# Rank sums copied out of PSUM by ScalarE before VectorE weights from them

## What was changed

ScalarE copies banks 2 and 3 into a double buffer `sums` in bf16 right after the exponential of the same step. VectorE's weight instruction reads `sums`. TensorE's rank matmuls of a step wait for the copy of the step before, where they waited for its weight.

```diff
@@ -756,6 +756,7 @@
         half = sb("half", [128, HALVES_WIDTH], BF16)
         ex = sb("ex", [128, 2, 2, T])
         w = sb("w", [128, 2, 2, T])
+        sums = sb("sums", [128, 2, 2, T], BF16)
         u_front, u_dense = sb("u_front", [68, T]), sb("u_dense", [68, T])
         h_now = sb("h_now", [128, T])
         rank_front, rank_dense = sb("rank_front", [128, DH, T], BF16), sb("rank_dense", [128, DH, T], BF16)
@@ -803,6 +804,7 @@
         s_piece = [sem(f"c_piece_loaded{i}") for i in range(SLOTS)]
         s_cur = sem("c_row_promoted")
         s_X, s_D, s_ex, s_w, s_main, s_acc = (sem(n) for n in ("d_exponent", "d_rank_sum", "d_exp", "d_weight", "d_product", "d_head_copied"))
+        s_Dc = sem("d_rank_sum_copied")
         s_empty = [sem("c_bank5_emptied"), sem("c_bank6_emptied")]
         s_fs, s_fs2, s_fk = sem("c_score_product"), sem("c_score_product2"), sem("c_scores_used")
         s_fd = sem("c_front_vector_chain")
@@ -1022,7 +1024,7 @@
 
             def ranks(n, p):
                 if not (isinstance(n, int) and n == 0 and p == 0):
-                    pe.wait_ge(s_w, n * STEPS + p)
+                    pe.wait_ge(s_Dc, n * STEPS + p)
                 rank = rank_front if p < AHEAD else rank_dense
                 for j in range(2):
                     last = mm(ps[:, 2 + j, 0:T], pick[:, (p % HALF) * 2 + j, :], rank[:, p // HALF, :])
@@ -1229,6 +1231,12 @@
                     act.wait_ge(s_w, n * STEPS + (p - 1))
                 nc.scalar.activation(ex[:, p % 2, :, :], ps[:, 0:2, 0:T], ACT.Exp).then_inc(s_ex, 1)
 
+            def rank_sums(n, p):
+                act.wait_ge(s_D, n * STEPS + (p + 1))
+                if not (isinstance(n, int) and n == 0 and p < 2):
+                    act.wait_ge(s_w, n * STEPS + (p - 1))
+                nc.scalar.copy(sums[:, p % 2, :, :], ps[:, 2:4, 0:T]).then_inc(s_Dc, 1)
+
             def dense_head(h, n):
                 act.wait_ge(s_main, n * STEPS + HALF * (h + 1) if h >= 0 else n * STEPS)
                 nc.scalar.copy(kvT[:, GH + h % DH, :], ps[:, 4, 0:T]).then_inc(s_acc, 1)
@@ -1280,6 +1288,7 @@
             def step(p, kind, n):
                 if kind != "epilogue":
                     exponentials(n, p)
+                    rank_sums(n, p)
                 if p % HALF == 1 and not (kind == "first" and p == 1) and not (kind == "epilogue" and p > 1):
                     dense_head(p // HALF - 1, n)
                 for m in items(TURN_AT, p, kind):
@@ -1558,9 +1567,9 @@
                         done.then_inc(s_empty[1], 1)
 
             def weight(n, p):
-                dve.wait_ge(s_D, n * STEPS + (p + 1))
+                dve.wait_ge(s_Dc, n * STEPS + (p + 1))
                 dve.wait_ge(s_ex, n * STEPS + (p + 1))
-                nc.vector.scalar_tensor_tensor(w[:, p % 2, :, :], ps[:, 2:4, 0:T], float(K), ex[:, p % 2, :, :],
+                nc.vector.scalar_tensor_tensor(w[:, p % 2, :, :], sums[:, p % 2, :, :], float(K), ex[:, p % 2, :, :],
                                                ALU.is_gt, ALU.mult).then_inc(s_w, 1)
 
             def mask(m, kind, n):
```

## The computation

```
sim = einsum('pbnhd,pkhd->pbnhk', (x @ Wq_pk), pk_keys)   # 2 sides, 64 keys each
scores, idx = top_k(sim, 16)                              # per side
score = scores[0][..., :, None] + scores[1][..., None, :] # 16 x 16 pairs
final_scores, pk_idx = top_k(score, 16)                   # the best 16 pairs
kv = softmax(final_scores);  k = sum(kv * keys_table[ind]);  v = sum(kv * values_table[ind])
sim = q @ k, causal;  attn = softmax(sim);  out = (attn @ v) @ Wo
```

## The kernel as it stood

| what | value |
|---|---|
| median of 3 runs | 5,348.21 us |
| the profiled execution, its time and its span | 5,347.01 us and 5,345.1 us |
| dense section, first to last weight instruction | 1,217.4 to 5,304.5 us |
| busy share of the span | TensorE 78%, VectorE 80%, ScalarE 42%, GpSimd 60% |
| VectorE idle in front of the weight instruction | 513.4 us |
| chain that ended last, by engine | VectorE 44%, issue 17%, TensorE 16% |

### Profiler output for the unedited kernel

One profiled execution on the slowest core, in us unless ns is written; L12 is line 12 of the kernel. 1 busy time (PEld: TensorE's weight loads), 2 busy tenths in 40 slices (PEclk: granted clock), 3 DMA queues, 4 the chain that ended last, 5 costly groups with the idle time before them and its releaser, 6 DMA issues.

```text
span 5345.1 us, 95954 instructions
## 1 busy us (share of the span) xinstructions
PE 4161.9 (78%) x24372; PEld 2588.0 (48%) x24372; DVE 4270.0 (80%) x16637; ACT 2267.6 (42%) x5431; POOL 3191.0 (60%) x3410
## 2 busy tenths in 40 slices
PE   5666666607888888888788888888888888888897
PEld 4444443204455555555455555555555555555565
DVE  4566666598988889798989798979797989797932
ACT  3333333203444444444444445444444444444454
POOL 0011110036777777777777777777777777777773
PEclk8655555758999999999999999999999999999999
DMA  1000000202233232323232323232323232323231
GB/s 47 1 0 0 0 0 0 54 24 71 81 88 84 79 88 80 84 79 90 79 90 76 88 80 88 80 85 80 87 80 83 81 86 78 86 79 86 77 97 38
DMA packets 157914, 354.87 MB, mean 66 GB/s; under 512 B 71716, under 2 KB 75812, under 8 KB 156968
## 3 DMA queue, kind: packets, MB, share of 16 engines
q0 software_dynamic: 96912, 200.31, 14.4%
q1 hardware_dynamic: 60440, 148.26, 9.1%
HBM read 345.68 MB, written 4.61 MB: 66 GB/s over the span
## 4 chain that ended last, share of the span: by engine, by line
DVE 44%; issue 17%; PE 16%; ACT 1%; DVEq 1%; POOL 1%; DMA 0%; ACTq 0%; POOLq 0%
PE ps L952 16%; DVE topi L1377 6%; DVE w L1563 5%; DVE eq L1500 4%; DVE top L1371 4%; DVE sc L1383 3%; DVE eq L1508 2%; DVE cs L1383 2%; DVE hot L1530 2%; DVE sm L1573 2%; DVE idxf L1539 2%; DVE fin L1371 2%; DVE hot L1535 1%; DVE posi L1377 1%; DVE left L1341 1%
## 5 line engine op out<-in xcount | busy, mean ns | idle before, releaser
L940 POOL DMA_INDIRECT rows<-table_dram,idxT x3024 | 3103.2, 1026 | 1130.4 <-issue 762.2
L952 PE MATMUL ps<-w,dtab 128*128 128x375 f32 x4096 | 1518.8, 494 | 0.0
L1563 DVE SCALAR_TENSOR_TENSOR w<-ps,ex 128x750 f32<-128x750 f32 x1024 | 955.6, 933 | 513.4 <-PE ps L952 458.4
L952 PEld LDWEIGHTS ps<-w,dtab 128*128 128x128 f32 x4096 | 783.2, 199 | 360.3 <-issue 56.2
L1230 ACT ACTIVATE ex<-ps 128x750 f32<-128x750 f32 x1024 | 817.5, 798 | 312.4 <-PE ps L952 294.6
L952 PE MATMUL ps<-rank_dense,half 128*128 128x375 bf16 x1920 | 475.7, 330 | 570.9 <-DVE w L1563 569.4
L952 PEld LDWEIGHTS ps<-rank_dense,half 128*128 128x128 bf16 x1920 | 148.6, 98 | 1032.6 <-DVE w L1563 883.3
L952 PE MATMUL ps<-parts,half 128*128 128x375 bf16 x2176 | 559.2, 340 | 40.6 <-issue 23.5
L470 POOL COPY states<-n_h 64x32 f32 (+1 forms) x375 | 76.6, 204 | 848.3 <-DVE n_h L459 848.3
L363 PE MATMUL ps<-h_moving,early 128*64 128x32 f32 x2250 | 317.9, 297 | 242.3 <-DVE h_moving L456 242.3
L363 PEld LDWEIGHTS ps<-h_moving,early 128*64 128x64 f32 x2250 | 268.0, 220 | 434.1 <-DVE h_moving L456 434.0
(11 more groups left out here) (216 smaller groups left out, 6888.2 us busy)
## 6 DMA issues: line engine op xcount, KB each, us to landing
dtab<-dense_dram SPq DMA_DIRECT2D x256, 512.0 KB
rows<-table_dram,idxT POOLq DMA_INDIRECT x3024
xin<-x_dram SPq DMA_DIRECT2D x16, 187.5 KB
half<-halves_dram POOLq DMA_DIRECT2D x1, 1892.0 KB, 13.1
early<-early_dram SPq DMA_DIRECT2D x1, 1800.5 KB, 9.7
rows_in<-hh SPq DMA_DIRECT2D x16, 93.8 KB, 2.2
rows_in<-uu SPq DMA_DIRECT2D x16, 93.8 KB, 2.2
u_front<-rows_in SPq DMA_DIRECT2D x16, 93.8 KB
```

What stands on the lines that cost most here:

```text
L940: nc.gpsimd.indirect_dma_start(out=rows[:, place * GROUP + j, :], out_offset=None, in_=table[:, :], in_offset=bass.IndirectOffsetOnAxis(ap ...
L952: return nc.tensor.matmul(out_, lhsT, rhs, start=start, stop=stop, skip_group_check=open_bank)
L1563: nc.vector.scalar_tensor_tensor(w[:, p % 2, :, :], ps[:, 2:4, 0:T], float(K), ex[:, p % 2, :, :], ALU.is_gt, ALU.mult).then_inc(s_w, 1)
```

## Forecast, written ahead of the run

VectorE bounds most of each batch, TensorE some 40 us at its start. A gain of 2.6 us less 1.4 us, net 1.2 us times 15 batches, takes 18 us from 5,348: 5,330 us, range 5,285 to 5,365.

## Measured

The kernel now needs 2.4% more time.

The changed kernel took 5,474.57 us, median of 8 runs (5,463.2 to 5,481.65), against 5,348.63 us for 8 runs of the kernel before: a ratio of 1.0235, 95% interval 1.0219 to 1.0251, so 126 us slower. The forecast was 5,330 us.

The account below looks back on a forecast made before the run.

Parts of the forecast that it names:

- The weight instruction keeps its 933 ns: VectorE's weight, reading SBUF instead of PSUM: stays at 933 ns, since early-stage two-operand instructions took 550 against 546 ns.
- ScalarE has room for 817 us of copies: ScalarE, dense section: 1,024 added copies of 798 ns, about 817 us, raise its busy share from 42% to 58%.
- the copy's latency: Batch boundaries: weights come 0.8 us later and long copies delay an exponential by up to 0.8 us; about 1.4 us lost.
- The wait of the rank matmuls moves to the product matmul: TensorE, dense section: most of its 569.4 us of waiting moves one step later, harmless while VectorE is full.
- losing it pays only where VectorE is not full: Where VectorE runs out of work, TensorE arrives 1.5 to 2 us ahead, once or twice: about 2.6 us gained per batch.
- The strongest way to the other side: Copy precedes evictions in ScalarE's queue; TensorE waits 0.1 us more in half of 1,024 steps: 5,400 us; slower overall 0.14.

## Review

### Why the prediction was wrong

The main cause of the loss is GpSimd. The forecast weighed TensorE, VectorE and ScalarE and had no term for GpSimd: it put the effect of the operand's move on the gathers, GpSimd's indirect DMA instructions, at nothing without a reason. That is the step that failed. Moving the first operand of VectorE's weight instruction from PSUM to SBUF, and nothing else, made the kernel 128 us slower, 5,478.95 us; the change as made cost 126 us. The weight's own time stayed at 933 to 935 ns, but gathers that start inside one rose from 0.946 to 1.249 us on average, and all 3,024 from 1,026 to 1,095 ns. With 0.3 us between two gathers and 189 of them per batch, GpSimd's least time per batch went from 252 us, just under the 258.5 us that a batch took, to 265 us, which is what a batch takes now. TensorE then waits for gathered rows, 110.0 us against 24.5, and the others wait for TensorE.

The Trainium skill, SBUF — State Buffer, section "Who interferes with whom", says that a VectorE instruction with two SBUF inputs contends with a GpSimd instruction that reads SBUF, its second input coming through the shared read interface, and that issue order decides who blocks. For the gathers this trace agrees: a weight with one operand in PSUM left a gather that starts inside it at 0.946 us, and one with two in SBUF held such a gather up, 1.249 us. In the other order neither was held up here: a weight that starts during a gather took 934 ns, the others 937 ns, and the gathers are alike in both kernels (1.072 and 1.059 us).

Below, the early release is the part of the change by which TensorE's rank matmuls wait for the copy of the step before and no longer for its weight. "Half of the gathers" means both kernels with every second gather left out, so that GpSimd has time. Point by point:

- The weight instruction keeps its 933 ns, so VectorE loses nothing: right, 935 ns, but the wrong question to stop at. The two rows compared, 550 ns with both operands in SBUF and 546 ns with one in PSUM, told what the operand's place costs VectorE, in a stage in which GpSimd issued no gathers (the first starts at 1,117 us). They could not tell what it costs a neighbour.
- ScalarE has room for 817 us of copies: right in size, 802.2 us at 783 ns, and ScalarE's share rose to 54%. But the copy's latency was charged with 1.4 us per batch, 21 us in all. The copy alone, without SBUF operand and early release, cost 68 us: 4.2 us per batch, of which 2.6 us in the last eight steps and 1.5 us in the first eight. The place was right, the batch boundary; the term was too small by a factor of three.
- The wait of the rank matmuls moves to the product matmul, and losing it pays only where VectorE is not full, 2.6 us per batch, 39 us in all: right in part. Their wait fell from 570.9 us to 0, but the product matmul idles only 32.6 us. TensorE now waits for VectorE's instructions that free banks 5 and 6, of the attention and of the exponents' input (by one 288.3 us, 1.3 before; by the other 177.2 us, 34.8 before). With half of the gathers, undoing the early release cost 37 us, 1.2 of its 1.9 us per batch in the first eight steps: place and size near the forecast. With all gathers the release gave nothing and cost 25 us, and GpSimd was busy 25.8 us longer with it: from 1,300 to 5,000 us, 501 gathers started inside a weight, 200 of them over 1.2 us, against 472 and 176 without the release. Why they meet oftener was not separated.
- The strongest way to the other side was that the copy delays ScalarE's evictions of banks 5 and 6, 5,400 us. The run went the other side, but not by this way: TensorE's waits that end with ScalarE's copy of the attention's probabilities out of bank 6 were 3.8 us before and 3.5 us after, those for any other ScalarE copy under 2 us, where this way had 51 us.

The parts do not add. The operand alone cost 128 us, the copy alone 68 us, both together without the early release 106 us. That both together cost less than the operand alone goes with their gathers, busy for 3,285.2 us against 3,319.1 us. That the copy's latency hides behind GpSimd where GpSimd sets the pace is likely, and was not tested by itself. With half of the gathers the change still cost 36.5 us (5,351.33 against 5,314.8 us), so it would have been slower without GpSimd's limit too. The copy's 68 us less the release's 37 us come near that, but the 68 us were measured with all gathers, so this is an argument and no proof.

A `sums` tile in f32 was not tried. The kernel before has f32 instructions with two SBUF operands that hold gathers up in the same way (below), so the type is unlikely to be what matters.

### What to carry to other kernels

Before an operand moves from PSUM to SBUF for VectorE, count the SBUF operands that the instruction then has, and ask what GpSimd does meanwhile; the instruction's own duration will not show it. An engine's room is read from its longest waits and from what it must do per batch with its fixed gaps, not from its busy share: 189 x (1.03 + 0.305) us stood in the trace before at 98% of a batch's 258.5 us. And a copy that frees a producer early pays only if the loop that it lengthens has slack: here the copy alone took 68 us, and the early release gave 37 us back with half of the gathers and none with all of them.

### What the runs showed that was not expected

A gather that starts inside a weight with two SBUF operands is held up for what is left of the weight less 0.13 us, within 0.005 us in nearly all of 156 cases (1.56 us for one that began 0.20 us into a weight of 0.94 us, against 0.95 us), while one that is already under way is not delayed. Even before the change, VectorE's f32 comparisons and products of two SBUF operands over 1,600 columns (1.82 us each) did this: from 1,400 to 3,000 us the 76 gathers that started inside one averaged 1.88 us, and the 44 that started inside the one-operand reduction of the same size 0.95 us.
